# Moving the weight loads of the local layers to later points of the GpSimd stream

## The edit

The load of wqkv moves from the head of GpSimd's stream to behind its first arithmetic and a wait for the transposes of chunk 2. The loads of wo and w1 move to the end of GpSimd's key scaling for tile 0, that of w2 to the same point of tile 1. The loads of the second layer stay where they were.

```diff
             load_gain(0)
             load_tab(0)
 
-            load_wqkv(0)
-
             pool.wait_ge(v_xn, 1)
             pool.wait_ge(d_small, 48)
             g.tensor_scalar(x_state[:, 0:BACK, :], xn[:, 0, QW - BACK:QW, :], valid[:], None, ALU.mult).then_inc(g_xs, 1)
-            load_wo(0)
-            load_w1(0)
-            load_w2(0)
+            pool.wait_ge(t_xT, 3)
+            load_wqkv(0)
 
             for t in range(NT):
...
                     load_tab(t + 1)
+                if t == 0:
+                    load_wo(0)
+                    load_w1(0)
+                if t == 1:
+                    load_w2(0)
                 if t == LAYER_END[0]:
```

## The computation

```python
xn = layernorm(x)                                  # x: (1, 4096, 256)
# global attention: 16 heads of 16, gated weights
qkv = xn @ (gate(qkv_mask) * qkv_weight).T
attn = softmax(q @ k.T * 256 ** -0.5) @ v @ (gate(out_mask) * out_weight).T + gate(bias_mask) * bias
# local branch: 2 layers, windows of 128 tokens, each sees itself and the one before
for l in range(2):
    q, k, v = split(shift_token(h) @ wqkv[l])      # 256 -> 3 x 512, 8 heads of 64
    q, k = rotary(l2norm(q) * q_scale[l], l2norm(k) * k_scale[l])
    h = h + local_softmax(q, k, v) @ wo[l]
    a, g = split(layernorm(shift_token(h)) * ln_g[l] + ln_b[l]) @ w1[l] + b1[l]
    h = h + (a * gelu(g)) @ w2[l] + b2[l]
out = x + attn + h
```

## Where the time went without the edit

| | |
|---|---|
| median of 3 runs | 884.52 us (884.28 to 885.44) |
| the profiled execution, its own time | 885.96 us |
| its span on the slowest core | 884.1 us (the others 870.2 to 881.8) |
| TensorE busy | 752.6 us, 85% of the span |
| VectorE busy | 526.2 us, 60% |
| ScalarE busy | 480.8 us, 54% |
| GpSimd busy | 154.1 us, 17% |
| stretch 22 to 44 us: DMA share, rate | 0.98, 318 GB/s |
| stretch 22 to 44 us: TensorE busy, granted clock | 14.47 us, 1.00 |
| stretch 44 to 66 us: DMA share, rate, granted clock | 0.51, 164 GB/s, 0.77 |

### One profiled run, no edit

How to read it: one execution, slowest core, us unless ns; L and a number is a source line. 1 busy time by engine, 2 the same in 40 slices (tenths; PEclk the granted TensorE clock), 3 DMA queues, 4 the chain that set the end, 5 groups by cost and what they waited for, 6 DMA issues and landing times.

```text
span 884.1 us, 10982 instructions; the slowest of 8 cores (870.2 to 884.1 us)
## 1 busy us (share of the span) xinstructions
PE 752.6 (85%) x3882; PEld 316.2 (36%) x3882; DVE 526.2 (60%) x846; ACT 480.8 (54%) x1006; POOL 154.1 (17%) x172
## 2 busy tenths in 40 slices
PE   3697988786879887999879888878997989899988
PEld 2454544542345321334323213223333433333434
DVE  6556477769954568775454867676777463521201
ACT  1365444131545544676663545557774565889672
POOL 3102332023220022210002111231111002411000
PEclk9979996797999997999999969999999999999989
DMA  7955356500330200527514030635303020430000
GB/s 198 315 163 166 82 179 143 88 1 0 60 61 1 39 10 1 137 43 98 106 63 80 1 59 2 83 63 99 49 1 49 1 37 2 95 48 2 1 0 24
DMA packets 37085, 58.60 MB, mean 66 GB/s; under 512 B 6375, under 2 KB 25191, under 8 KB 35747
## 3 DMA queue, kind: packets, MB, share of 16 engines
q1 hardware_dynamic: 31798, 43.87, 25.2%
q0 software_dynamic: 2064, 10.88, 4.2%
q10 hardware_dynamic: 3168, 3.15, 1.1%
HBM read 46.03 MB, written 11.80 MB: 65 GB/s over the span
## 4 chain that ended last, share of the span: by engine, by line
PE 61%; DVE 20%; ACT 10%; issue 5%; DMA 4%; SPq 0%; POOL 0%; ACTq 0%; DVEq 0%
PE ps L772 13%; PE ps L760 11%; DVE maxima L1394 10%; PE ps L736 7%; PE ps L926 6%; PE ps L824 6%; ACT arena L1120 4%; PE ps L939 4%; DMA k_stage<-in_x 3%; PE ps L894 2%; PE ps L861 2%; PE ps L885 2%; PE ps L873 1%; PE ps L994 1%; PE ps L857 1%
## 5 line engine op out<-in xcount | busy, mean ns | idle before, releaser
L1394 DVE TENSOR_REDUCE maxima<-ps 128x2 f32<-128x1024 f32 x256 | 310.4, 1223 | 157.5 <-PE ps L736 156.8
L1120 ACT ACTIVATE arena<-ps 128x512 f32<-128x512 f32 x512 | 276.4, 599 | 182.4 <-PE ps L760 180.6
L760 PE MATMUL ps<-q_stage,k_stage 99*128 99x512 bf16 x512 | 165.4, 401 | 24.3 <-ACT arena L1120 13.9
L736 PE MATMUL ps<-k_max,q_max 64*128 64x512 bf16 x512 | 105.8, 412 | 47.5 <-DVE maxima L1394 37.3
L772 PE MATMUL ps<-arena,v_stage 128*32 128x512 f32 x1024 | 142.5, 630 | 0.0
L760 PEld LDWEIGHTS ps<-q_stage,k_stage 99*128 99x128 bf16 x512 | 35.6, 98 | 178.9 <-ACT arena L1120 93.7
L640 POOL TENSOR_TENSOR arena<-arena,tab 128x256 f32<-128x256 f32 x48 | 33.9, 735 | 321.8 <-issue 188.9
L824 PE MATMUL ps<-wqkv,xT 128*128 128x512 f32 x148 | 74.4, 628 | 7.1 <-issue 2.4
L736 PEld LDWEIGHTS ps<-k_max,q_max 64*128 64x128 bf16 x512 | 24.7, 94 | 144.6 <-DVE maxima L1394 90.8
L674 POOL TENSOR_TENSOR e_sb<-e_sb,rsum 128x512 f32<-128x512 f32 x38 | 39.4, 1038 | 171.0 <-DVE rsum L1486 171.0
L926 PE MATMUL ps<-e_sb,w 128*128 128x256 f32 (+3 forms) x240 | 60.3, 394 | 2.1 <-ACT e_sb L1176 2.1
(11 more groups left out here) (148 smaller groups left out, 748.8 us busy)
## 6 DMA issues: line engine op xcount, KB each, us to landing
k_stage<-k_parts SPq DMA_DIRECT2D x96, 128.0 KB, 5.3
k_parts<-k_stage SPq DMA_DIRECT2D x16, 384.0 KB, 4.0
k_max<-k_parts SPq DMA_DIRECT2D x48, 128.0 KB, 5.9
v_in<-v_tiles SPq DMA_DIRECT2D x16, 256.0 KB, 6.1
k_stage<-in_x ACTq DMA_DIRECT2D x6, 512.0 KB, 5.4
wqkv<-in_wqkv POOLq DMA_DIRECT2D x2, 1536.0 KB, 10.7
w<-in_w POOLq DMA_DIRECT2D x2, 1364.0 KB, 10.5
v_tiles<-v_in SPq DMA_DIRECT2D x4, 512.0 KB, 4.7
```

The costliest lines, as they stand in the source:

```text
L736: ins = mm(ps[:, bank + rg, :], q_max[r, hg % 2, hp, w * P:w * P + P], k_max[r, hp, ch * CQ:ch * CQ + CQ], start=True, stop=True)
L760: mm(ps[:, score_bank(hg, jt, h), :], k_stage[0:KALL, k % RING, h, at:at + P], q_stage[0:KALL, hg % 2, h, :], start=True, stop=True).then_ ...
L1120: nc.scalar.activation(probs[:, e % PROBS, :], ps[:, score_bank(hg, jt, h), :], ACT.Exp).then_inc(a_exp, 1)
L1394: v.tensor_reduce(maxima[:].rearrange("p (r x) c -> p r x c", r=2)[:, :, hp * QW + w, ch:ch + 1], ps[:, bank:bank + 2, :], AX.X, ALU.max). ...
```

## On the chip

New time over old: 0.9918, so faster.

| | before | after |
|---|---|---|
| median time | 886.33 us (13 runs) | 879.51 us (13 runs) |
| ratio after to before | | 0.9918, 95% interval 0.9889 to 0.9948 |
| the profiled execution, its own time | 885.96 us | 877.25 us |
| span of the slowest core | 884.1 us | 875.4 us |
| spans of all cores | 870.2 to 884.1 us | 869.8 to 875.4 us |

The change is worth 0.8%, about 7 us. The 884.52 us given ahead of the prediction is the median of the first three of these 13 runs of before. Two of the 13 runs of after took 956 and 959 us, with the cores of one die at a lower clock; the medians count them and the ratio leaves such runs out.

The account below looks back on a forecast made before the run. The prediction took the first 135 us as mostly a relay between VectorE, ScalarE and TensorE, stalled once by a late x load: 884.5 - 5.3 - 1.9 + 0.5 = 877.8 us, range 873.5 to 882.5.

Parts of the forecast that it names:

- 5.3 us off for the wait: Before chunk 3's statistics: VectorE's idle time of 5.26 us, spent waiting for x, goes; -5.3 us.
- Another 1.9 us for TensorE's lower clock behind the gap: Four matmuls of L994 behind the gap, on the chain, take 3.76 us against 1.88 before it; about 1.9 us off.
- 0.5 us back for collisions at the new places: Moved weight loads meet x loads and stores at their new places; 0.5 us put down against the gain.
- All 4.1 MB of weights taken together as the cause: At chunk 3: wqkv, wo, w1, w2 in flight delay x; with them away it lands at about 30 us.
- The new places as harmless: wqkv, from about 34.3 us, ends about 44, before chunk 4 is wanted at 49; wo, w1 start near 76, w2 near 115.
- The rest moving to the end as it is: Behind the chunks everything follows in order, so the remaining gain should reach the end: 884.5 - 6.7 = 877.8 us.
- The three terms of the forecast: Opening stage: -5.3 us VectorE idle time, -1.9 us TensorE clock, +0.5 us collisions; together -6.7 us.

## Review

### Why the prediction was right, and where a term was off

**The main cause.** The time fell from 886.3 to 879.5 us because VectorE no longer waits for the x of chunk 3 in the opening stage, where eight chunks of x pass from engine to engine. In the profiled execution of before six of eight cores waited 5.3 to 7.7 us there, as that load of x took 16.5 to 19.3 us to land beside 4.1 MB of weights; after the change none waited. (A stretch from one chunk to another, below, runs from the start of VectorE's statistics of the one to those of the other.) Three runs bear on the cause, measured on a chip where the kernel before took 884.7 us. With only wo, w1 and w2 moved (2.6 MB, which before were issued close to that x load, on the slowest core in the 2.4 us ahead of it) no core waited and the kernel took 878.6 us, all of the gain. With only wqkv moved (1.5 MB) four cores still waited and it took 884.1 us. And with the whole change plus nine memsets, which hold VectorE up for 5.9 us at that very place on all eight cores, it took 885.7 us: the wait alone, without the transfers, brings the old time back.

**5.3 us off for the wait, and not the 11 us by which the load was late: right.** VectorE had been busy until 35.8 us anyway, so only its idle time of 5.26 us could go. The stretch from chunk 2 to chunk 3 shrank by 4.7 us in the mean of the cores, from 15.2 to 10.5 us, and by 4.6 on the slowest core.

**Another 1.9 us for TensorE's lower clock behind the gap: the term that was mis-sized.** The four matmuls of one projection do run at half clock behind the long gap (3.76 us against 1.96 after). But two such groups follow the gap, and only on three of eight cores was the second, the one on the chain, at half clock throughout. There the stretch from chunk 3 to chunk 4 was 15.3 us against 14.0: 1.3 us, and 0.5 in the mean of the cores. The Trainium skill, page "TensorE: Matmul & The Clock Gate", section "Part 1: The HAM clock gate", lists in its table an idle state at 1.2 GHz and a busy state at 2.4 GHz. The traces agree: the same four matmuls take 1.9 us or 3.8 us, with a few values between, such as 2.81 us on one core.

**0.5 us back for collisions at the new places: right in size, wrong in kind.** After the change no core waited for x of chunk 4, and for a store of the keys only one core did, 0.72 us. What was given back is 0.8 us on five of eight cores, from a side effect: the wait placed ahead of the wqkv load also holds back GpSimd's multiply of the rotary table. On those five cores it then runs beside a VectorE subtraction, which takes 1.48 us instead of 0.69; on the other three it falls beside the statistics, which take 1.40 us as everywhere. With wqkv left at the head the subtraction takes 0.69 us on all cores. The Trainium skill, page "SBUF — State Buffer", section "Who interferes with whom", says that VectorE and GpSimd share a pair of ports, and that a VectorE tensor_tensor with both inputs in SBUF contends with a GpSimd operation that reads there. The trace agrees (0.79 us longer beside a multiply of 0.75 us).

**All 4.1 MB of weights taken together as the cause: right, but the parts don't add.** Moving wqkv alone already took 3.4 us off the stretch from chunk 2 to chunk 3 (15.2 to 11.8 us in the mean of the cores). But with wqkv at its new place and the other three at their old one, ScalarE waited up to 3.1 us for stores of the split keys on the four cores that no longer waited for x, and little of the gain reached the end. Moving the other three alone took off all of the wait, although wqkv was still issued 3 to 6 us ahead of the x load. The forecast moved all four as one and didn't say that 2.6 MB of them would do.

**The new places as harmless: right, but by less room than was assumed.** With all four weights issued behind the transposes of chunk 2 the kernel took 886.1 us, no gain at all. The prediction priced only a late load of x; stores it named as traffic. What suffers there is a store: ScalarE waited 4.9 to 7.3 us for the buffers of the split keys to be written out, and from chunk 3 to chunk 4 it took 21.0 us instead of 14.0.

**The rest moving to the end as it is: true for the mean, not as a rule.** The stretch from the first scores to the end took 626.6 us before and 626.3 after in the mean of the cores. Yet with four memsets added to the whole change, a delay of 2.6 us at chunk 3, the kernel took 5.6 us longer than with the whole change alone (884.7 against 879.0 us). A large part of the excess goes with a clock that stayed at half speed longer near 585 us, for a reason that stays open.

**Total.** 877.8 us was forecast and 879.5 measured; a gain of 6.7 us was forecast, and it is 6.8 by the medians (886.33 to 879.51) and 7.3 by the ratio. That closeness is in part luck. In the profiled executions the slowest core (core 5 before, core 3 after) gained 8.7 us. The three terms of the forecast made up 5.8 of them: 4.55 for the wait, with what the subtraction gave back already taken off, and 1.28 for the clock. The other 2.9 came from elsewhere: core 5 of before had reached chunk 2 1.5 us later, and it took 1.7 us longer from chunk 7 to the first scores (162.0 us against 160.3; 157 to 158 on the other cores of before), with a granted clock of 0.73 from 132 to 176 us. The average core gained 5.7 us. Nothing in the forecast reckoned with that.

### What to carry to other kernels

- Before moving a prefetch, find which load or store was in flight beside it and late, and price it by the idle time of the engine that waited, not by the lateness of the transfer. Then check every other user of the same bandwidth at the new place, stores that free a buffer too.
- Move the parts of a prefetch one at a time: here 2.6 of 4.1 MB gave the whole gain, and the gains of the parts don't add up.
- Where the metric is the slowest of several cores, read the waited-for row on all of them: here two cores without the wait already showed the time after the change.
- A wait put into an engine's stream for one instruction delays all that follows it; look at what that work will now run beside.

### What the runs showed of the hardware

- An x load of 512 KB, usually landed in 5.4 us, took 16.5 to 19.3 us on six of eight cores beside 4.1 MB of weights on another queue, and 6.2 and 6.9 us on the other two. On the slowest core 0.5 MB in 16.5 us is 32 GB/s, while the core moved 318 GB/s in that stretch. With 2.6 MB beside it, it took 12.7 to 15.8 us where it was issued behind the 1.4 MB of w1, and 5.7 to 7.4 us where it was issued ahead of them. The Trainium skill, page "DMA: Bandwidth & Descriptors", section "Queues, rings and completion order", says that each DMA engine takes turns between the queues that have work, a packet at a time; by estimate a share of a tenth is less than equal turns between three queues would give if packets were alike, and the runs don't say why.
- After a wait of TensorE of 2.9 us near 585 us the granted clock was 0.66 for 5 us in one execution, and after one of 3.3 us 0.50 for 10 us in another, in kernels that do the same work there. The stretch from the first scores to the end was 3.2 us longer in the mean of the cores.
- A VectorE subtraction of 128x512 took 1.48 us instead of 0.69 when a GpSimd multiply of 0.75 us ran beside it; the statistics (1.39 to 1.41 us for four) were not longer beside that same multiply. The subtraction was the one stretched although it had begun 0.17 us ahead of the multiply.
